# One hop of two counts fewer groups: 120 in 19 blocks instead of 124 in 20

## The chip, the cores and the metric

The kernel runs on one core of a Trainium2 chip. The metric is the device time of one execution in microseconds, the median of three runs. Engines are named as in the profile: PE is TensorE, PEld its weight loads, DVE is VectorE, ACT is ScalarE, POOL is GpSimd, SP is SyncE, which only issues DMAs here.

## What is computed

The reference is a graph network over 6250 nodes with 256 features and 100,000 edges, sorted by their target. First comes a gated message layer over the edges with a residual and a layer norm. Then two hops of normalised summing, then a linear layer and a log softmax, a residual and a layer norm. The hops are what matters here:

```
deg  = segment_sum(ones, col)                      # edges and a self loop per node
norm = rsqrt(deg)[row] * rsqrt(deg)[col]
for _ in range(2):
    h = segment_sum(h[row] * norm[:, None], col, num_segments=6250)
logits = h @ W.T + b
```

Since the edges are sorted by target, and the targets are drawn as the square of a uniform number, the first targets have many edges each and the last ones few.

## The kernel before

The 6250 nodes are 49 blocks of 128 rows (NB, L197), the edges 196 groups of 512 (NG, L192), each of four tiles of 128. After the edge stage, which ends at about 1490 us, come the two hops. A hop handles the edges in two ways.

The first 124 groups (DENSE, L21), 496 tiles, are counted. For a span of four target blocks a table `counts` is filled, with the number of edges from each source to each target, and a target block is then the product of its counts with all 49 blocks of rows (`parts`): 49 steps of one 512-column matmul each. The counts are the same in both hops. Hop one builds them and keeps 16 of the 20 blocks in DRAM (`counts_saved`); the last four stay in place. Hop two multiplies those four first and loads the others back into a ring of three slots (L828 to L840).

Building goes by entries, which are one, two or four tiles that share a window of targets. There are 460 entries. For each tile DVE writes two one-hot tables (`make_codes`, L2145), PE multiplies them into a PSUM bank (`build`, L1140), with one more small matmul for a source carried over from the tile before (L1154), and ACT copies the bank into `counts` (`evacuate`, L1565). Each copy waits for the one before it, since windows overlap. Entries of up to ten columns take one bank of four in turn; wider ones take two banks, so a build waits until the copy two entries back is done.

The other 72 groups (SPARSE, L212) are gathered. POOL fetches the rows of a group's 512 sources by four indirect DMAs into one of four slots (`gather`, L881), DVE makes one-hots of the targets (`hot_hop`), PE multiplies the two (`scatter_hop`, L1211; eight matmuls of 256 columns) and DVE adds the result into `agg` (`add_hop`). A slot is free once its group was scattered.

PE's order is written out ahead by planners. In hop one (`turns`, L160) every turn holds one scattered group, some entries to build and some steps, spread over eight places. An entry may be taken once the steps are done that free its blocks, and as long as the turn's cost stays under TENSOR_TURN (600) for PE and SCALAR_TURN (610) for ACT; what PE's cost leaves of its limit is filled with steps. So the two limits and the number of turns set how entries and steps are mixed. The 98 steps of the last two blocks come after the last turn, and the turning of the rows for hop two (`scale_row` and `lower_turned` on DVE, `upper_hop_rows` on ACT, stores to `hop_table1` by SP) runs beside them. POOL's gathers of hop two wait for these stores.

In hop two (`plan_last`, L588) PE does STEPS_AHEAD (110) steps before the first turn, the four blocks in place interleaved row by row; after it up to 19 steps a turn, fewer where a turn also holds a tile of the last stage (logits, softmax, norms).

At the start of the kernel DVE prepares the codes of all tiles and checks that the input fits the plan (`mark_covered`, `check_spans`), between the tiles of the first product.

Of the kernel before, what the change touches and what calls it, by code (L numbers as in the profile page):

```python
# [9 lines left out]
P = 128  # L10
# [22 lines left out]
STEP_COST, SCATTER_COST, TENSOR_TURN, SCALAR_TURN = 21, 100, 600, 610  # L33
LAST_COST, LAST_TURN, STEPS_AHEAD, SPREAD_FROM = 130, 500, 110, 14
# [23 lines left out]
class Dense:  # L58
# [7 lines left out]
    def __init__(self, nodes, edges, blocks):  # L66
        self.tiles = DENSE * TILES
# [8 lines left out]
        for k in range(SEGMENTS):  # L76
            self.first.append(0 if k == 0 else min(u for u, (n, many, _) in enumerate(self.units)
                                                   if self.upper[n + many] >= self.span * k))
            self.last.append(max(u for u, (n, _, _) in enumerate(self.units) if self.lower[n] < self.span * (k + 1)))
# [3 lines left out]
        self.blocks = BLOCKS * SEGMENTS  # L83
        self.steps = self.blocks * blocks
        self.per_block = blocks

# [45 lines left out]
    def touches(self, e):  # L132

        n, _, width = self.unit(e)
        return min((self.upper[n] + width - self.span * self.segment(e)) // P, BLOCKS - 1)
# [24 lines left out]
    def turns(self, groups):  # L160
# [3 lines left out]
        complete = [self.complete(m) for m in range(self.blocks - 2)]  # L164
# [13 lines left out]
        assert entry == self.entries and step == self.steps - 2 * self.per_block  # L178
# [8 lines left out]
def gnn_kernel(nc, x, src, dst, edge_attr, W1, b1, W2, b2, Wg, bg, gamma, beta, Wl, bl, out):  # L187
# [19 lines left out]
    ND, NE, NA, NM = plan.tiles, plan.entries, plan.tile_entries, plan.blocks  # L207
# [3 lines left out]
    DR = DENSE // 2  # L211
    SPARSE = NG - DENSE  # L212
    WIDEST = max(width for _, _, width in RUNS)
    PITCH = plan.span + WIDEST
    assert DENSE % 2 == 0 and (RUN + 1) * P < 2048 and plan.first[0] == 0 and SHARED < plan.first[1]
    assert all((end - first) % many == 0 for first, end, many, _ in plan.runs)
    assert all(w * NB <= 512 or w % 2 == 0 and w * NB <= 1024 for _, _, w in RUNS)
    entry_ends, step_ends = plan.turns(SPARSE)
# [5 lines left out]
    counts_saved = nc.dram_tensor("counts_saved", (NM - BLOCKS, P, NB, P), F16, kind="Internal").ap()  # L224

    with ExitStack() as ctx:
# [38 lines left out]
        ROW = 4 * ND  # L265


        def scratch(name, k, dt=F32):
            return at(name, 75264 + k * ROW if k < 3 else 99904 + (k - 3) * ROW, [P, ND], dt)

# [80 lines left out]
        covered = sb("covered", [P, 2])  # L351
# [4 lines left out]
        low_c = sb("low_c", [P, ND])  # L356
# [3 lines left out]
        first_of_hop = sb("first_of_hop", [P, SPARSE])  # L360
        next_of_hop = sb("next_of_hop", [P, SPARSE])

# [97 lines left out]

        HOP_PAIRS = (2 * PAIRED - DENSE) // 2
        assert 0 < 2 * HOP_PAIRS <= SPARSE

        def add_of(turn):

            return turn // 2 if turn < 2 * HOP_PAIRS else turn - HOP_PAIRS

        def opens_bank(turn):
            return turn == 0 or add_of(turn) != add_of(turn - 1)

        def closes_bank(turn):
            return turn == SPARSE - 1 or add_of(turn) != add_of(turn + 1)

        def adds_of(turns):

            return add_of(turns - 1) + closes_bank(turns - 1) if turns else 0

        def adds_through(turns):

            return add_of(turns - 1) + 1 if turns > 0 else 0  # L480

        def bank_of_turn(k, turn):

            n = add_of(turn)
            return 6 + n % 2 if k == 0 or turn < SPREAD_FROM else (6, 7, 0, 1)[n % 4]

        def turns_added(k, turn):

            return max([add_of(t) + 1 for t in range(turn)
                        if add_of(t) < add_of(turn) and bank_of_turn(k, t) == bank_of_turn(k, turn)], default=0)  # L490
# [63 lines left out]
        MIXED = (NM - 1) // CHUNK  # L554
        MIXED_FIRST, MIXED_END, LATEST = CHUNK * MIXED, CHUNK * (MIXED + 1), CHUNK * (NC - 1)
        turn_over = [(CHUNK * c, CHUNK * (c + 1)) for c in range(MIXED)] + [(MIXED_FIRST, NM - 2)]
        turn_over += [(NM, MIXED_END + CHUNK)] + [(CHUNK * c, CHUNK * (c + 1)) for c in range(MIXED + 2, NC - 1)]
        turn_over += [(LATEST, NB - 3), (NB - 3, NB), (NM - 2, NM)]
# [3 lines left out]
        assert MIXED_FIRST < NM - 2 and NM < MIXED_END and complete[MIXED] > DENSE >= complete[MIXED - 1]  # L562
# [4 lines left out]
        KEPT_BLOCKS = NM - BLOCKS  # L567
        late_blocks = list(range(KEPT_BLOCKS, NM)) + list(range(CHUNK * MIXED, KEPT_BLOCKS)) + list(range(CHUNK * MIXED))
        assert sorted(late_blocks) == list(range(NM)) and sorted(late_rows) == list(range(NB))

        def late_step(step):


            if step < BLOCKS * NB:
                return step % BLOCKS, step // BLOCKS
            return BLOCKS + step // NB - BLOCKS, step % NB

        def late_done(steps):
            return steps // NB if steps >= BLOCKS * NB else 0

        def late_bank(i):
            return i if i < BLOCKS else 4 + i % 2
# [5 lines left out]
        def plan_last():  # L588
# [3 lines left out]
            ends, halves = [STEPS_AHEAD], []  # L592
            for turn in range(SPARSE):
                tiles = 0
                while tiles < 2 and len(halves) < CHUNK * (NC - 1):
                    c = LAST[len(halves) // CHUNK]
                    if turn <= complete[c] - DENSE or dense_until(c) and (turn < 1 or late_done(ends[-2]) < dense_until(c)):
                        break
                    if tiles and ends[-1] < plan.steps:
# [3 lines left out]
                ends.append(min(plan.steps, ends[-1] + (LAST_TURN - SCATTER_COST - LAST_COST * tiles) // STEP_COST))  # L603
            assert ends[SPARSE - 2] == plan.steps
            assert len(halves) == CHUNK * (NC - 1)
            return ends, halves + list(range(2 * SPARSE, 2 * SPARSE + NB - len(halves)))

        late_ends, last_halves = plan_last()
# [90 lines left out]
        def _(sp):  # L699
# [103 lines left out]
            for m in range(KEPT_BLOCKS):  # L803
                j = m % BLOCKS
                sp.wait_ge(S["evac_done"], plan.complete(m) + 1)
                sp.wait_ge(S["column_added"], added(plan.complete(m) + 1))
                sp.dma_start(counts_saved[m], counts[:, 0:NB, P * j:P * (j + 1)]).then_inc(S[f"counts_kept{j}"], 16)
# [4 lines left out]
            def load_x3(q):  # L812
# [4 lines left out]
                else:  # L817
                    sp.wait_ge(S["h1_multiplied"], NM)
                sp.dma_start(last_rows(q), by_block(x3_saved, whole_rows(c))).then_inc(S[f"x3_moved{c}"], 16)

            sp.wait_ge(S["h0_multiplied"], NM)
# [3 lines left out]
            for kept in range(BLOCKS):  # L825
                sp.wait_ge(S[f"counts_kept{kept}"], 16 * (KEPT_BLOCKS // BLOCKS))
# [28 lines left out]
        def _(pool):  # L855
# [86 lines left out]
            for g in range(DENSE, NG):  # L942
                gather(hop_table[0], hop_rows, HOP_SLOTS, DENSE, "h0_gathered", (("h0_scattered", 1),), g)

            pool.wait_ge(S["hop_stored1"], 16 * all_turned)
            for g in range(DENSE, NG):
                gather(hop_table[1], hop_rows, HOP_SLOTS, DENSE, "h1_gathered", (("h1_scattered", 1),), g)
# [3 lines left out]
        def _(pe):  # L951
# [47 lines left out]
            def spread_bases():  # L999
# [8 lines left out]
                for bank, rows in ((6, min_rows), (7, span_rows)):  # L1008
                    last = nc.tensor.matmul(banks[:, bank, 0:ND], ones[0:DR, :],
# [1464 lines left out]
```

## Time and profile before

| | us |
|---|---|
| median of three runs | 2413.9 (2413.17 to 2414.51) |
| the profiled execution | 2411.79 |
| its span in the trace | 2409.7 |
| edge stage | to about 1490 |
| hop one, first scatter to last step | 1551 to 1996 |
| hop two, POOL's gathers | 2009 to 2376 |

The profile is of one execution. Busy time of an engine is a sum over its instructions, and a matmul that waits for its weights counts as busy. Waits name what released the engine. A turn is read in PE's timeline as the time from one group's first scatter to the next one's; turn 5 of hop one begins at 1589.14 us, turn 31 at 1741.23, turn 45 at 1828.12, and the steps behind the last turn at 1974.99.

### The profile page before, as it was taken

To read this page: it belongs to the slowest core of one execution; us is meant where nothing else is said; L and a number is where in the kernel's file an instruction comes from. 1 tells how busy PE (TensorE), PEld (TensorE's weight loads), DVE (VectorE), ACT (ScalarE), POOL (GpSimd) and SP (SyncE) were. 2 spreads that over 40 slices of the span, in tenths; PEclk is the share of its full clock that TensorE was granted. 3 is DMA by queue.
4 is the path that set the end of the run, shared out by engine and by line. 5 is a ranking of instruction groups with operands and counts; after the bars stand their busy time and mean duration, and the time that the engine had idled before them with its cause. 6 is when DMAs were issued, how large, how long until landed. Compare 5 with 4: busy or idle time off the path is not lost. (4 is left out here: it accounts for less than half of the span.)

```text
span 2409.7 us, 47693 instructions
## 1 busy us (share of the span) xinstructions
PE 2249.0 (93%) x15564; PEld 1767.6 (73%) x15564; DVE 1975.3 (82%) x4624; ACT 1650.2 (68%) x3212; POOL 1491.8 (62%) x1449
## 2 busy tenths in 40 slices
PE   7979999999999999999999996798999999999973
PEld 4469999999999999999999995244455554555542
DVE  4859999999999989989999999998888863436664
ACT  2168888888888889899998896467776741112233
POOL 0056777777666566566665653367667744777773
PEclk9989999999999999999999998799999999999986
DMA  6366666666666566666666652355666526776652
GB/s 231 134 183 192 192 189 190 188 191 174 177 177 177 173 175 188 189 174 194 190 191 184 187 174 86 105 137 145 178 167 171 159 81 203 261 256 207 197 157 86
DMA packets 276203, 422.36 MB, mean 175 GB/s; under 512 B 127666, under 2 KB 198596, under 8 KB 273908
## 3 DMA queue, kind: packets, MB, share of 16 engines
q0 software_dynamic: 90368, 281.11, 39.6%
q1 hardware_dynamic: 170076, 116.99, 16.2%
q10 hardware_dynamic: 15512, 21.17, 2.5%
q8 instruction: 131, 2.15, 0.4%
q14 instruction: 116, 0.95, 0.1%
HBM read 354.78 MB, written 64.37 MB: 174 GB/s over the span
## 5 line engine op out<-in xcount | busy, mean ns | idle before, releaser
L887 POOL DMA_INDIRECT gathered<-p_table,src_t x784 | 820.5, 1047 | 437.4 <-PE banks L1066 214.9
L887 POOL DMA_INDIRECT gathered<-hop_table,src_t x576 | 584.2, 1014 | 286.2 <-issue 156.8
L1089 PE MATMUL banks<-w_hi,hidden_hi 128*128 128x256 f32 x1568 | 460.1, 293 | 4.1 <-ACT banks L1470 3.6
L1089 PE MATMUL banks<-w_lo,hidden_hi 128*128 128x256 f32 x1568 | 442.3, 282 | 0.0
L1089 PE MATMUL banks<-w_hi,hidden_lo 128*128 128x256 f32 x1568 | 441.9, 282 | 0.0
L1585 ACT CAST counts<-banks 128x588 f32 (+4 forms) x460 | 309.5, 673 | 120.5 <-ACT counts L1585 55.8
L1953 DVE SCALAR_TENSOR_TENSOR hidden_lo<-banks,hidden_hi 128x512 fp32r<-128x512 f32 x392 | 267.4, 687 | 69.3 <-ACT hidden_hi L1456 67.9
L1089 PEld LDWEIGHTS banks<-w_hi,hidden_hi 128*128 128x128 f32 x1568 | 297.9, 190 | 8.3 <-ACT banks L1470 4.9
L1089 PEld LDWEIGHTS banks<-w_lo,hidden_hi 128*128 128x128 f32 x1568 | 298.7, 190 | 0.0
L1089 PEld LDWEIGHTS banks<-w_hi,hidden_lo 128*128 128x128 f32 x1568 | 297.9, 190 | 0.0
L1178 PE MATMUL banks<-parts,counts 128*128 128x512 f16 x980 | 291.4, 377 | 1.5 <-ACT counts L1585 1.4
L1973 DVE TENSOR_TENSOR msg_lo<-room,msg_hi 128x512 fp32r<-128x512 f32 x392 | 281.6, 718 | 10.1 <-ACT msg_hi L1463 10.1
L1965 DVE TENSOR_TENSOR room<-banks,gate 128x512 f32<-128x512 f32 x392 | 269.5, 687 | 11.7 <-issue 4.3
L1463 ACT CAST msg_hi<-room 128x512 fp32r<-128x512 f32 x392 | 244.2, 623 | 40.0 <-DVE room L1965 39.3
L1151 PE MATMUL banks<-codes,low_hot 128*128 128x294 f16 (+4 forms) x787 | 219.1, 335 | 52.8 <-DVE codes L2162 38.2
L1221 PE MATMUL banks<-gathered,hot_half 128*128 128x256 f16 x1152 | 221.0, 282 | 45.5 <-DMA gathered<-hop_table,src_t 45.4
L1456 ACT ACTIVATE hidden_hi<-banks 128x512 fp32r<-128x512 f32 x392 | 236.6, 604 | 2.0 <-PE banks L1066 1.8
L1221 PEld LDWEIGHTS banks<-gathered,hot_half 128*128 128x128 f16 x1152 | 112.1, 100 | 171.5 <-DMA gathered<-hop_table,src_t 56.9
L1470 ACT COPY banks<-bias_core 128x512 f32<-128x512 f32 x392 | 235.2, 600 | 0.0
L1066 PE MATMUL banks<-ident,gathered 128*128 128x128 f32 x1568 | 234.9, 272 | 0.0
L1066 PEld LDWEIGHTS banks<-ident,gathered 128*128 128x128 f32 x1568 | 196.2, 140 | 52.2 <-issue 0.4
L1487 ACT COPY banks<-gathered 128x512 f32<-128x512 f32 x392 | 218.5, 601 | 9.6 <-DMA gathered<-p_table,src_t 9.6
(218 smaller groups left out, 4971.2 us busy)
## 6 DMA issues: line engine op xcount, KB each, us to landing
ea<-in_edge_attr SPq DMA_DIRECT2D x196, 128.0 KB, 3.4
counts_saved<-counts SPq DMA_DIRECT2D x16, 1568.0 KB, 9.7
ring<-counts_saved SPq DMA_DIRECT2D x16, 1568.0 KB, 8.1
gathered<-p_table,src_t POOLq DMA_INDIRECT x784
p_table<-p_t ACTq DMA_DIRECT2D x48, 256.0 KB, 2.0
gathered<-hop_table,src_t POOLq DMA_INDIRECT x576, 3.6
hop_table<-parts SPq DMA_DIRECT2D x10, 896.0 KB
x_saved<-x_room SPq DMA_DIRECT2D x7, 896.0 KB, 6.1
```

Of the source, the lines that this page charges most:

```text
L887: pool.indirect_dma_start(out=rows[:, n % slots, j, :], out_offset=None, in_=table[:, :], in_offset=bass.IndirectOffsetOnAxis(ap=src_t[:, ...
L1066: last = nc.tensor.matmul(banks[:, k, turned_at(j)], gathered[:, s, j, columns], ident[:, :], start=False, stop=j == TILES - 1, is_transpo ...
L1089: last = nc.tensor.matmul(banks[:, 4 + half, j % 2 * H:(j % 2 + 1) * H], lhs, rhs, start=False, stop=n == len(products) - 1, skip_group_ch ...
L1178: last = nc.tensor.matmul(banks[:, 4 + m % 2, 0:H2], counts[:, b, P * (m % BLOCKS):P * (m % BLOCKS + 1)], parts[:, b, :], start=place_in = ...
L1221: last = nc.tensor.matmul(banks[:, bank_of_turn(k, turn), 0:H], hot_half[:, turn % HOT_TURNS * TILES + j, :], hop_rows[:, turn % HOP_SLOTS ...
L1456: nc.scalar.activation(hidden_hi[s][k], banks[:, k, :], ACT.Relu).then_inc(S["hidden_upper"], 1)
L1463: nc.scalar.copy(msg_of(msg_hi, s, half), msg_of(msg, s, half)).then_inc(S["msg_upper"], 1)
L1470: nc.scalar.copy(banks[:, 4 + half, :].rearrange("p (j n) -> p j n", j=2), bias_core.unsqueeze(1).to_broadcast([P, 2, H])).then_inc(S["cor ...
L1585: nc.scalar.copy(in_blocks_of(e, coming.pop(0) + shared, width - shared), product_of(e, int(shared))).then_inc(S["evac_done"], 1)
L1953: nc.vector.scalar_tensor_tensor(out=hidden_lo[s][k], in0=banks[:, k, :], scalar=0.0, in1=hidden_hi[s][k].bitcast(F32), op0=ALU.max, op1=A ...
L1965: nc.vector.tensor_tensor(msg_of(msg, s, half), banks[:, 4 + half, :].rearrange("p (j n) -> p j n", j=2), gate[s][:, 2 * half:2 * half + 2 ...
L1973: nc.vector.tensor_tensor(msg_of(msg_lo, s, half), msg_of(msg, s, half), msg_of(msg_hi, s, half).bitcast(F32), ALU.subtract).then_inc(S[f" ...
```

## The change

Hop one now counts 120 groups in 19 blocks and gathers 76; hop two counts 124 in 20 blocks and gathers 72, as before. What depends on the number (turns, pairs of turns, semaphore counts, masks of the last blocks) gets one value for each hop. The builds of the last 16 tiles, entries 444 to 459, move from hop one's turns to the beginning of hop two, and with them their codes on DVE and their copies on ACT, which now stand behind ACT's last piece of rows. Nine of them stand among the steps ahead of turn 0, five in turn 0 and two in turn 1. Their banks are 2, 3 and 4, 5 in turn. Hop two's first four blocks are now multiplied one after the other instead of interleaved, in two banks, and STEPS_AHEAD falls from 110 to 49. TENSOR_TURN falls from 600 to 535, LAST_TURN rises from 500 to 505. The waits that are new: build 445 waits for the last two blocks of hop one to be added, the first transpose of the last stage and SP's loads of the last weights wait for all copies.

```diff
-DENSE = 124
+DENSE = (120, 124)
+COUNTED = (19, 20)
-STEP_COST, SCATTER_COST, TENSOR_TURN, SCALAR_TURN = 21, 100, 600, 610
-LAST_COST, LAST_TURN, STEPS_AHEAD, SPREAD_FROM = 130, 500, 110, 14
+STEP_COST, SCATTER_COST, TENSOR_TURN, SCALAR_TURN = 21, 100, 535, 610
+LAST_COST, LAST_TURN, STEPS_AHEAD, SPREAD_FROM = 130, 505, 49, 14
+BUILDS_AHEAD, BUILDS_A_TURN = (0, 12, 28, 36, 44) + (49,) * 4, 5
...
+        self.early = min(e for e in range(self.entries) if self.unit(e)[0] == DENSE[0] * TILES)
+        self.steps = [counted * blocks for counted in COUNTED]
...
+        if e >= self.early:
+            assert wide
+            return [2, 3] if (e - self.early) % 2 == 0 else [4, 5]
         return [2 * (e % 2), 2 * (e % 2) + 1] if wide else [e % 4]
...
-            while entry < self.entries and self.free_after(entry) * self.per_block <= step:
+            while entry < self.early and self.free_after(entry) * self.per_block <= step:
...
         def late_step(step):
-            if step < BLOCKS * NB:
-                return step % BLOCKS, step // BLOCKS
-            return BLOCKS + step // NB - BLOCKS, step % NB
+            return step // NB, step % NB
...
-            for turn in range(SPARSE):
+            for turn in range(SPARSE[1]):
...
+                ready = NB * min([i for i in range(BLOCKS) if built_for(late_blocks[i]) > entries[-1]], default=LATE_BLOCKS)
+                on_tensor = SCATTER_COST + LAST_COST * tiles
+                entry = entries[-1]
+                while entry < min(NE, entries[-1] + BUILDS_A_TURN):
+                    on_tensor += int(plan.tensor_cost(entry))
+                    entry += 1
+                entries.append(entry)
+                ends.append(max(ends[-1], min(ready, ends[-1] + (LAST_TURN - on_tensor) // STEP_COST)))
...
             sp.wait_ge(S["h0_multiplied"], HOP_BLOCKS)
+            sp.wait_ge(S["evac_done"], NE)
...
                 wait_count(pe, S["evac_done"], plan.last_in_banks(e) + 1)
+                if e == EARLIER + 1:
+                    pe.wait_ge(S["h0_dense_added"], HOP_BLOCKS)
...
                     for step in range(STEPS_AHEAD):
+                        if step in BUILDS_AHEAD:
+                            build(EARLIER + BUILDS_AHEAD.index(step))
                         multiply_late(step)
-                for turn in range(SPARSE):
+                for e in range(EARLIER + BUILDS_AHEAD.index(STEPS_AHEAD), late_entries[0]):
+                    build(e)
...
-                for e in range(NE):
+                for e in range(EARLIER):
                     evacuate(e)
                 for piece in range(PIECES):
                     upper_hop_rows(piece)
+                if in_order:
+                    for e in range(EARLIER, NE):
+                        evacuate(e)
...
+                else:
+                    for n in range(2):
+                        for a in tile_entries[EARLIER + n]:
+                            make_codes(a + CODES_AHEAD)
                 for turn in range(HOT_TURNS - 1):
                     hot_hop(k, turn)
```

## Rows read from the trace of the kernel before

**Rows 1.** The page, section 4: the chain by line, shares of the span.
```profile
POOL gathered L887 11%; ACT counts L1585 5%; PE banks L1178 5%; PE banks L1151 2%; PE banks L1221 1%; DVE codes L2162 1%; DVE low_hot L2155 1%; ACTq L1585 0%; DMA gathered<-hop_table,src_t 0%; DVE hot_half L2194 0%; DVE counts L2176 0%; DMA hop_table<-parts 0%; PE banks L1154 0%; DVE agg L2184 0%; DVE carry L2159 0%
```

**Rows 2.** Stretches: length, busy PE, PEld, DVE, ACT, POOL (instructions), PE clock, DMA, GB/s.
```profile
1589.14:1741.23 152.09, 140.69 (x906) 70.98 (x905) 132.84 (x476) 114.05 (x188) 108.41 (x103) 1.00 0.58 154
1741.23:1828.12 86.89, 84.49 (x588) 46.40 (x586) 74.28 (x250) 67.80 (x98) 59.49 (x56) 1.00 0.68 177
1828.12:1974.87 146.75, 145.72 (x946) 83.43 (x944) 115.64 (x358) 93.86 (x117) 99.99 (x96) 1.00 0.49 132
...
2020.92:2302.90 281.98, 270.06 (x1490) 153.71 (x1489) 141.82 (x336) 52.67 (x120) 214.34 (x223) 0.99 0.67 222
...
1673.78:1684.48 10.70, 7.35 (x47) 2.58 (x44) 10.22 (x37) 8.40 (x15) 8.26 (x9) 1.00 0.33 97
```

**Rows 3.** ACT by line and form, 1589.14 to 1741.23: busy us, mean ns, idle before.
```profile
L1585 ACT CAST counts<-banks 128x490 f32 x109 | 66.6, 611 | 22.6 <-ACT counts L1585 15.4 <-PE banks L1154 7.1
L1585 ACT CAST counts<-banks 128x392 f32 x57 | 32.6, 572 | 10.2 <-ACT counts L1585 8.0 <-PE banks L1154 2.1
L1585 ACT CAST counts<-banks 128x588 f32 x22 | 15.2, 691 | 5.4 <-ACT counts L1585 3.8 <-PE banks L1154 1.6
```

**Rows 4.** ACT by line and form, 1741.23 to 1828.12.
```profile
L1585 ACT CAST counts<-banks 128x588 f32 x98 | 67.8, 692 | 19.1 <-ACT counts L1585 16.3 <-PE banks L1154 2.5 <-PE banks L1151 0.4
```

**Rows 5.** ACT by line and form, 1828.12 to 1974.87.
```profile
L1585 ACT CAST counts<-banks 128x686 f32 x74 | 57.1, 772 | 24.2 <-PE banks L1154 15.4 <-ACT counts L1585 8.6 <-issue 0.2
L1585 ACT CAST counts<-banks 128x784 f32 x40 | 34.8, 869 | 20.1 <-PE banks L1154 18.0 <-ACT counts L1585 2.1
```

**Rows 6.** Waits, 1589.14 to 1741.23: us in total, times, longest.
```profile
PEld banks L1151 <- ACT counts L1585: 31.9, 75, 2.2
```

**Rows 7.** POOL's timeline in hop two, first and last gather: start, us.
```profile
2009.04 0.94 POOL L887 DMA_INDIRECT gathered<-hop_table,src_t  x1 [42.79 <-DMA hop_table<-parts]
...
2375.18 0.95 POOL L887 DMA_INDIRECT gathered<-hop_table,src_t  x1 [0.30 <-issue]
```

**Rows 8.** PE's timeline at hop one's end: scatters, the last 98 steps, hop two's.
```profile
1973.90 1.26 PE L1221 MATMUL banks<-gathered,hot_half 128*128 128x256 f16 x10
1974.99 21.48 PE L1178 MATMUL banks<-parts,counts 128*128 128x512 f16 x98
1996.31 1.03 PE L1204 MATMUL banks<-parts,counts 128*128 128x512 f16 x4
```

**Rows 9.** PE's timeline: a build of width 16, and the step behind it.
```profile
1965.33 0.49 PE L1151 MATMUL banks<-codes,low_hot 128*128 128x392 f16 x2
...
1965.68 0.81 PE L1178 MATMUL banks<-parts,counts 128*128 128x512 f16 x3
```

**Rows 10.** PE's timeline: the last scatters before turns 20 and 21.
```profile
1673.67 0.38 PE L1221 MATMUL banks<-gathered,hot_half 128*128 128x256 f16 x2
...
1679.03 0.38 PE L1221 MATMUL banks<-gathered,hot_half 128*128 128x256 f16 x2
```

**Rows 11.** ACT's timeline: its last piece of rows for hop two.
```profile
2000.31 0.63 ACT L1553 ACTIVATE parts<-agg 128x512 f16<-128x512 f32 x1 [3.00 <-DVE agg L2184]
```

**Rows 12.** POOL by line, in hop one (1528 to 1970) and hop two (2009 to 2380).
```profile
L887 POOL DMA_INDIRECT gathered<-hop_table,src_t x288 | 304.6, 1058 | 156.0 <-issue 69.7 <-PE banks L1221 63.2 <-DMA hop_table<-parts 23.1
...
L887 POOL DMA_INDIRECT gathered<-hop_table,src_t x288 | 279.6, 971 | 130.2 <-issue 87.1 <-DMA hop_table<-parts 42.8 <-PE banks L1221 0.3
```

**Rows 13.** DVE's timeline at the setup: first and last of six mask instructions.
```profile
111.14 0.14 DVE L1782 TENSOR_SCALAR covered<-place 128x1 f32<-128x1 f32 x1
...
112.08 0.15 DVE L1785 TENSOR_SCALAR covered<-covered 128x1 f32<-128x1 f32 x1
```

**Rows 14.** The page, section 6: loads of the ring, KB each, us to landing.
```profile
ring<-counts_saved SPq DMA_DIRECT2D x16, 1568.0 KB, 8.1
```

**Rows 15.** DVE by line and form in hop one: the two code tables of a tile.
```profile
L2155 DVE TENSOR_SCALAR low_hot<-wide,low_c 128x128 f16<-128x128 f16 x550 | 148.9, 271 | 29.8 <-PE banks L1154 25.7 <-PE banks L1151 1.7
...
L2162 DVE TENSOR_SCALAR codes<-wide,code_c 128x784 f16<-128x784 f16 x40 | 17.5, 438 | 0.0
```

More of the change, by code:

```diff
@@ L163, in turns @@
         entry_ends, step_ends = [entry], [step]
-        complete = [self.complete(m) for m in range(self.blocks - 2)]
+        complete = [self.complete(m) for m in range(COUNTED[0] - 2)]
         for _ in range(groups):
@@ L177, in turns @@
             step_ends.append(step)
-        assert entry == self.entries and step == self.steps - 2 * self.per_block
+        assert entry == self.early and step == self.steps[0] - 2 * self.per_block
         return entry_ends, step_ends
@@ L206, in gnn_kernel @@
     plan = Dense(N, E, NB)
-    ND, NE, NA, NM = plan.tiles, plan.entries, plan.tile_entries, plan.blocks
+    ND, NE, NA = plan.tiles, plan.entries, plan.tile_entries
+    EARLIER = plan.early
     SHARED = plan.shared
@@ L596, in plan_last @@
                     c = LAST[len(halves) // CHUNK]
-                    if turn <= complete[c] - DENSE or dense_until(c) and (turn < 1 or late_done(ends[-2]) < dense_until(c)):
+                    if turn <= complete[c] - DENSE[1] or dense_until(c) and (
+                            turn < 1 or late_done(ends[-2]) < dense_until(c)):
                         break
-                    if tiles and ends[-1] < plan.steps:
+                    if tiles and ends[-1] < plan.steps[1]:
                         break
@@ L825, in _ @@
             for kept in range(BLOCKS):
-                sp.wait_ge(S[f"counts_kept{kept}"], 16 * (KEPT_BLOCKS // BLOCKS))
+                sp.wait_ge(S[f"counts_kept{kept}"], 16 * sum(place_of(m) == kept for m in range(KEPT_BLOCKS)))
             loaded = 0
@@ L1352, in _ @@
                     hop_anywhere(k)
-            for half in range(2 * SPARSE, last_half):
+            for half in range(2 * SPARSE[1], last_half):
                 last_stage(half)
@@ L1820, in check_spans @@
                         yield
-                accuse(ND - 1, ND, some[:, ND - 1:ND], plan.span * SEGMENTS, ALU.is_ge)
+                for dense, counted in zip(DENSE, COUNTED):
+                    accuse(TILES * dense - 1, TILES * dense, some[:, TILES * dense - 1:TILES * dense], P * counted, ALU.is_ge)
                 accuse(0, 1, least[:, 0:1], 0.0, ALU.is_gt)
@@ L1857, in decide @@
                     for e, end, firsts in plan.pieces(k):
-                        nc.vector.tensor_scalar(some[:, e:end], expected[:, firsts], plan.span * float(k), 0.0, ALU.subtract,
+                        nc.vector.tensor_scalar(some[:, e:end], expected[:, firsts], float(plan.base(k)), 0.0, ALU.subtract,
                                                 ALU.max)
@@ L2321, in hop @@
                     if turn and k == 1:
-                        for i in range(late_done(ends[turn - 1]), late_done(ends[turn])):
+                        for i in range(late_done(ends[turn - 1]) if turn > 1 else 0, late_done(ends[turn])):
                             add_dense(1, i)
@@ L2411, in hop_anywhere @@
                 else:
-                    for half in range(2 * SPARSE):
+                    for half in range(2 * SPARSE[1]):
                         last_stage(half)
@@ L2449, in _ @@
                 hop_anywhere(1)
-            for half in range(2 * SPARSE, last_half):
+            for half in range(2 * SPARSE[1], last_half):
                 last_stage(half)
```

304 lines of the change are left out of this document (167 added, 137 removed).

## The prediction

> **What bounds the kernel now.** I read the chain of waits first [rows 1]: after the edge stage it is made of POOL's gathers (11% of the span), ScalarE's copies of the counts (5%) and TensorE's products with them (5%). So two stages matter, and each has its own bound. Then the table by stretches [rows 2]. Hop one runs in turns; PE is busy for 140.69 of 152.09 us in turns 5 to 30, for 84.49 of 86.89 in turns 31 to 44, for 145.72 of 146.75 in the rest. That looks like PE all along, but busy PE includes waiting weight loads, so I read ACT by form in the same stretches. Turns 5 to 30 [rows 3]: 114.4 us busy, 27.2 us waiting for its own last copy (each copy waits for the one before it), 10.8 us for PE: together 152.4, the whole stretch. Turns 31 to 44 [rows 4]: 67.8 + 16.3 and only 2.9 us for PE, of 86.89. Here ACT's chain of copies sets the pace. In the last stretch it waits 33.4 us for PE [rows 5]; there PE sets it. PE's weight loads for the builds waited 31.9 us for ACT in the first stretch [rows 6]. Hop two is POOL's: 288 gathers from 2009.04 to 2375.18 [rows 7], 1.276 us apart, 5.10 us a turn. I follow hop one's end, which starts POOL, and then ask whether anything can hold POOL up.
>
> **Prices.** A step (one 512-column product) costs (1996.31 - 1974.99)/98 = 0.217 us; a turn's eight scatter halves 8 x 0.109 = 0.87 us (ten in 1974.99 - 1973.90) [rows 8]. A build of width 16 with its carry costs 0.35 us (1965.33 to 1965.68) [rows 9]; by columns 0.31 for width 14, 0.27 for width 12. A copy costs ACT, with its own 0.166 us of waiting (16.3 us over 98 copies), 0.692 + 0.166 = 0.858 at width 12, 0.938 at 14, 1.035 at 16 [rows 4, 5]. What ACT's chain does when PE has nothing to hold it shows in turn 20, which has no steps: seven copies, 5.36 us (1673.67 to 1679.03) [rows 10], though PE had 2.5 us of work (seven builds of 0.23 by columns and the scatters).
>
> **Hop one.** The sum of PE's work falls: 49 steps out (10.6), 16 builds out (5.6), four turns more (3.5): 12.7 us less. Whether that shows depends on where the planner takes it out. I worked both plans through from their constants. Up to turn 30 the entries are the same, turn for turn (57 to 246 in turns 5 to 30), since the limit for ACT, 610, is left; only the steps shrink, 263 for 305. So in the stretches that ACT paces, PE is given less beside the same ACT work, and the deficit is paid later.
> Turns 5 to 30: 42 steps less, 9.1 us. ACT's chain can't go below 114.4 + 27.2 = 141.6, so the gain lies between 0 and 9.1. Only where ACT waited for PE does it count: 10.8 us against 31.9 us the other way, a quarter. I take -2.5.
> Entries 246 to 346: before, 86.89 us and a third of a turn more, 88.8. After, it takes turns 31 to 47, with 218 steps for some 160, because entries now run ahead of the steps that free their blocks and are held: thirteen turns of seven entries, which ACT paces at 7 x 0.858 = 6.0 us (78.1), and four short ones of 2, 3, 3 and 1 entries with 17, 16, 16 and 19 steps, which PE paces (68 x 0.217 + 9 x 0.27 + 4 x 0.87 = 20.7). 98.8, so +10. Had PE and ACT overlapped without loss, it were PE's whole sum, 218 x 0.217 + 100 x 0.27 + 17 x 0.87 = 89.1, or +0.3: the two ends of this term. A turn lasts as long as the slower of the two, because builds have two or four banks and can't run ahead, so I take +10.
> The rest, from 1830.0 to 1974.99: 145 us before. After, 28 turns: twelve of six width-14 entries with 9 or 10 steps (ACT 6 x 0.938 = 5.63, PE 4.9): 67.5; three of five width-16 entries: 15.5; thirteen that PE paces, with 192 steps and 11 entries: 192 x 0.217 + 13 x 0.87 + 11 x 0.33 = 56.6; and some 2 us at the end, where turns with scatters alone must wait for gathers. 141.6, so -3.4 (down to PE's sum alone, 130.4, or -14.6).
> Hop one ends 4.1 us later. The 98 products behind the last turn, which hide the turning of the rows, stay as they are, and so does what follows up to POOL's first gather.
>
> **Hop two.** PE starts with 49 steps and nine builds before turn 0, where it had 110 steps. The builds add 16 x 0.35 = 5.6 us to PE. ACT's new copies stand behind its last piece of rows (2000.31, 0.63 us) [rows 11] and come 1.035 us apart; build 446, which needs the first of them, stands at step 28, 8 us after hop one's end, when it is done. The last four builds ahead go at ACT's pace. I get some 16 us from hop one's end to the first scatter: 2012.4 on the old clock, where the first gathers land at about 2016. Before, the first scatter came at 2020.92. So PE waits some 3 us, no gather slot is freed later, and POOL doesn't notice. From there to turn 57 PE has 931 steps (202), 7 builds (2.5), 58 turns (50.5) and 28 tiles of the last stage, at most 1.34 us each (the plan counts 130 for one and 21 for a step): 292 us against 58 x 5.10 = 296. It follows the gathers closely, with no lead, and the later tiles (turns 60 to 66 instead of 58 to 64) still end before the gathers do. New waits: SP waits for all copies before it loads the last weights and the ring; those weights are used some 80 us later. DVE makes two tiles of codes ahead of its first one-hots, about 1.4 us that PE's steps cover. POOL starts as late as hop one ends, and 366 us of gathers [rows 7] and the end behind them are unchanged.
> **What POOL pays.** A gather took 1058 ns in hop one and 971 in hop two [rows 12]; the difference, 288 x 0.087 = 25 us, goes with the 550 tiles of codes that DVE makes in hop one, 0.046 us a tile. Sixteen tiles in hop two: +0.7. The Trainium skill (SBUF — State Buffer, "SBUF: two separate sides") says that a VectorE instruction in a two-port mode holds the port by which POOL writes its descriptors, and that POOL then stands still for all of it. By these rows it is far less than that on the mean; what it would be in full is the last rival.
> **Setup.** Six more small DVE instructions for the two masks, 0.19 us apart (111.14 to 112.08 for six) [rows 13], and one more check. They lie between tiles that PE paces, which may hide them all: 0 to +1.2, I take +0.5.
> Sum: +4.1 + 0.7 + 0.5 = +5.3. The profiled execution took 2411.8 us (span 2409.7 and 2.1 around it), so 2417.1; the median of the runs is 2.1 above it: **2419 us**.
>
> **Rivals.** One: PE was the bound after all, and its removed work shows: -12.7 + 1.2 gives 2402. For it, PE's busy shares in rows 2; against it, rows 4, where ACT waits for PE for 2.9 of 86.89 us, and rows 10. Two: PE and ACT overlap half as well as they could, terms of about -4, +5 and -6 (-5, and +1.2 for the rest): 2410, and level up to 2418 with a little less of it. It decides at whether a short turn lets ACT catch up; rows 10 speak against, since its copies are started by PE in order. Three: hop two holds POOL up. The first load of the ring is asked for once the fourth block has taken 14 rows: step 56 in the old order, step 161 in the new one. It is used at step 196, now 35 steps and two scatters later, some 9 us; it takes 8.1 us [rows 14]. If PE stops there, it has no lead left. A gather of turn t+4 starts 20.4 us after that of turn t; scatter t is done some 13 us after it, so POOL waits from 7.4 us of lateness on. A stop of 15 us would cost 7.6: 2427. Against: the load's median, and PE's room of 4 us or more over the hop. Four: each code instruction in hop two stops POOL for as long as it lasts: 16 x (0.271 + 0.438) = 11.3 us [rows 15] for the 0.7, giving 2430; that is the Trainium skill's rule (same section) taken in full. Rows 12 price it at a sixteenth of that. That the change doesn't do what it says I rule out: the plans' ends are asserted.
> The clock changes nothing here: in turns 20 and 21 PE was busy 7.35 of 10.70 us and the granted clock stayed 1.00 (2.4 GHz) [rows 2], so ACT-paced turns cost none of it.
>
> **How the numbers follow.** Forecast 0.50 (2413 to 2425), rival one 0.20 (2398 to 2408), two 0.17, three 0.09, four 0.04. What a measurement of this kernel can tell from no change is about 0.2%, 4.8 us. Slower by more: most of the forecast (0.38) with three and four, 0.51. Same: rival two's 0.15 and 0.12 of the forecast, 0.27. Faster: rival one and the rest of two, 0.22. The range leaves out the low half of rival one and most of three and four: 2402 to 2426.
>
> **What would show it.** Turns of seven entries keep 5.4 us (width 10) and 6.0 us (width 12), with more of PE's builds waiting for ACT than now; short turns of 16 to 19 steps stand between them from turn 36 on. Entry 246 is reached at about the same time as now, entry 346 some 8 us later, hop one's last scatter some 4 us later. POOL's first gather of hop two moves by the same amount, and the gathers stay 1.276 us apart without a wait for PE. I am wrong if seven-entry turns shrink with their steps, if ACT's waits for PE vanish in the last stretch, or if POOL waits for scatters in hop two.

## The result, and the profile after

The changed kernel took 2420.31 us (median of 8 runs, 2418.69 to 2423.23), the kernel before 2412.05 us in 8 runs of the same kind. The ratio is 1.0036, 95% interval 1.0026 to 1.0045: some 8 us slower, where 5 us were forecast. The profiled execution took 2422.14 us with a span of 2420.2, and so lies 1.8 us above the median.

The chain of waits of the changed kernel, by line (shares of the span), answers to [rows 1]:

```profile
POOL gathered L926 8%; ACT counts L1634 8%; PE banks L1219 4%; PE banks L1245 2%; PE banks L1262 2%; DVE codes L2220 1%; PE banks L1192 1%; DVE low_hot L2213 1%; DMA gathered<-hop_table,src_t 1%; PE banks L1288 0%; ACTq L1634 0%; ACTq L1607 0%; DMA hop_table<-parts 0%; DVE hot_half L2252 0%; DVE counts L2234 0%
```

ScalarE's copies (counts, L1634) hold 8% of the path where they held 5%: hop one has moved further towards ACT. A turn begins at its group's first scatter. Counted so in both traces, turn 5 begins at 1589.14 us before and 1587.83 after, turn 31 at 1742.24 and 1741.04, turn 45 before at 1829.15, turn 48 after at 1841.82; the 1741.23 and 1828.12 of [rows 2] are the last scatters of turns 30 and 44, some 1 us earlier. Some lengths in the expectations below (106.4 and 89.2 us) were taken between other scatters and are up to 1 us off these. The table by stretches has the same columns as [rows 2] (length, then busy time and instructions of each engine, granted clock, DMA share, GB/s). First the changed kernel: turns 5 to 30; entries 246 to 346 (turns 31 to 47); the rest up to the last scatter; the products behind it.

```profile
1587.83:1741.04 153.21, 141.79 (x890) 69.36 (x889) 133.84 (x474) 114.86 (x189) 108.75 (x105) 0.99 0.57 153
1741.04:1841.82 100.78, 94.36 (x634) 52.40 (x633) 79.58 (x264) 69.11 (x100) 71.55 (x69) 1.00 0.64 169
1841.82:1981.89 140.07, 135.25 (x857) 75.05 (x856) 107.38 (x323) 77.83 (x98) 100.56 (x100) 1.00 0.52 141
1981.89:2003.05 21.16, 21.16 (x101) 9.61 (x99) 14.79 (x20) 10.45 (x7) 0.00 (x0) 1.00 0.45 151
```

The kernel before, by the same boundaries: turns 5 to 30, 31 to 44, and the rest.

```profile
1589.14:1742.24 153.10, 141.70 (x912) 71.57 (x911) 133.81 (x480) 114.81 (x190) 108.87 (x104) 1.00 0.57 153
1742.24:1829.15 86.91, 84.51 (x588) 46.42 (x587) 74.34 (x250) 67.80 (x99) 59.51 (x57) 1.00 0.69 178
1829.15:1974.99 145.84, 144.81 (x939) 82.93 (x938) 114.73 (x354) 93.10 (x116) 99.51 (x96) 1.00 0.49 132
```

Turns 5 to 30 took 153.10 us before and 153.21 after, although 22 products (4.8 us of PE) are gone from them: 305 were issued there, and now 283. Entries 246 to 346 took 88.9 us (turns 31 to 44 and a third of turn 45, 1.9 us) and now 100.78: +11.9. The rest took 143.9 and now 140.07: -3.8. In the long middle stretch PE is busy for 94.36 us, ACT for 69.11, and neither fills it. Its thirteen turns of seven entries, with 10 products each, take 6.18 us on the mean; the fourteen before, with 13 products each, took 6.21. So three products less shorten such a turn by nothing that can be seen, and the four short turns, 20.4 us, stand beside them. ACT by form in turns 5 to 30 (busy us, mean ns, idle before and what ended it), as in [rows 3]:

```profile
L1634 ACT CAST counts<-banks 128x490 f32 x109 | 66.6, 611 | 21.7 <-ACT counts L1634 16.0 <-PE banks L1195 5.7
L1634 ACT CAST counts<-banks 128x392 f32 x57 | 32.6, 572 | 10.1 <-ACT counts L1634 8.3 <-PE banks L1195 1.7
L1634 ACT CAST counts<-banks 128x588 f32 x23 | 15.9, 689 | 6.7 <-ACT counts L1634 3.9 <-PE banks L1195 2.8
```

Busy 115.1, own waits 28.2, waits for PE 10.2: again the whole stretch, as in [rows 3]. The wait for PE, which was to shrink with the products, is nearly as it was (10.8).

Hop two, POOL's first two gathers and its last (start, us, idle before and what ended it), which answer to [rows 7]:

```profile
2016.30 1.01 POOL L926 DMA_INDIRECT gathered<-hop_table,src_t  x1 [39.57 <-DMA hop_table<-parts]
2017.61 0.95 POOL L926 DMA_INDIRECT gathered<-hop_table,src_t  x1 [0.30 <-issue]
...
2385.65 0.95 POOL L926 DMA_INDIRECT gathered<-hop_table,src_t  x1 [0.30 <-issue]
```

The first gather comes 7.3 us later than before, the last 10.5, and the end behind it is 34.55 us away (34.52 before). The parts of the 10.5: turn 5 reached 1.3 us earlier, +0.1, +11.9 and -3.8 in the three stretches, -0.2 in the products behind, +0.5 up to the first gather, +3.2 between first and last gather.

Two of these are partly the draw of one execution. In thirteen profiles, of both kernels and of the variants below, turn 5 came anywhere between 1584.0 and 1593.1 us; of these, the three others with the change's own plan up to there had it at 1588.8, 1590.3 and 1593.1. And from first to last gather seven profiles with the change's hop two took 365.9 to 369.4 us (mean 367.9), of which the change's own is the longest; three with the old hop two took 366.1 to 368.1 (mean 366.9). Hop two's part is therefore nearer to +1 than to +3.

### The profile page after: what moved, and what is told of

Read it like the earlier page. It is cut to its first block and busy times, and to the rows that moved or that the text cites. A ratio compares the mean times of both kernels' runs of the same rounds, so it can differ in the third digit from the quotient of the medians.

```text
span 2420.2 us, 47704 instructions
## 1 busy us (share of the span) xinstructions
PE 2253.6 (93%) x15547; PEld 1766.0 (73%) x15547; DVE 1981.5 (82%) x4637; ACT 1650.3 (68%) x3212; POOL 1510.3 (62%) x1465
## 5 line engine op out<-in xcount | busy, mean ns | idle before, releaser
L926 POOL DMA_INDIRECT gathered<-hop_table,src_t x592 | 600.7, 1015 | 280.9 <-issue 164.5
L1634 ACT CAST counts<-banks 128x588 f32 (+4 forms) x460 | 309.4, 673 | 147.0 <-PE banks L1195 69.5
L1219 PE MATMUL banks<-parts,counts 128*128 128x512 f16 x931 | 284.6, 379 | 0.0
L1262 PE MATMUL banks<-gathered,hot_half 128*128 128x256 f16 x1184 | 226.1, 279 | 39.5 <-DMA gathered<-hop_table,src_t 39.2
L2252 DVE TENSOR_TENSOR hot_half<-wide,lo_t 128x512 f16<-128x512 f16 x148 | 101.7, 689 | 164.5 <-PE banks L1262 162.9
```

What stands on the lines that cost most here:

```text
L926: pool.indirect_dma_start(out=rows[:, n % slots, j, :], out_offset=None, in_=table[:, :], in_offset=bass.IndirectOffsetOnAxis(ap=src_t[:, ...
L1219: last = nc.tensor.matmul(banks[:, 4 + m % 2, 0:H2], counts[:, b, columns_of(m)], parts[:, b, :], start=place_in == 0, stop=place_in == NB ...
L1262: last = nc.tensor.matmul(banks[:, bank_of_turn(k, turn), 0:H], hot_half[:, turn % HOT_TURNS * TILES + j, :], hop_rows[:, turn % HOP_SLOTS ...
L1634: nc.scalar.copy(in_blocks_of(e, coming.pop(0) + shared, width - shared), product_of(e, int(shared))).then_inc(S["evac_done"], 1)
```

## Experiments: who paces hop one

The theory is the forecast's: in a turn of seven entries ScalarE's chain of copies sets the length, in a turn of many products TensorE does, and neither catches up in the other's turn. The rival is that TensorE's summed work is the bound.

**Fewer products.** Of blocks 0 to 9 of hop one only the first and last of the 49 products are issued (the rest of the product is left out):

```
+ if m < 10 and 0 < place_in < NB - 1:
+     return
```

> The changed kernel, but of each of hop one's blocks 0 to 9 only the first and the last of the 49 products are issued (the rest is left out): TensorE loses 470 steps of 0.217 us, 102 us, in turns 3 to 48; ScalarE's copies are all there. Theory (ScalarE paces the turns of seven entries): turns 31 to 35 keep 5.9 to 6.1 us; only the short turns 36, 39, 44, 47 and 48 fall, to POOL's 5.4 us or less, and turns 5 to 27 go from 5.65 to 5.4 us on the mean; hop one ends 6 to 12 us earlier, 2408 to 2414. Rival (TensorE's sum paces): every turn falls to POOL's pace, turns 31 to 35 to 5.4 us, and turns 5 to 48 from 258 to 238 us: 2398 to 2401.

Measured 2410.57 us, ratio to before 0.9996 (0.9986 to 1.0006), 10 us under the change. From its trace: turns 5 to 30; turns 31 to 47; of these, turns 31 to 35, and turn 36 alone; then PE's waits in turns 5 to 30 (us in total, times, longest).

```profile
1588.80:1740.38 151.58, 103.87 (x618) 40.11 (x617) 131.78 (x473) 114.39 (x189) 109.62 (x104) 0.94 0.58 155
1740.38:1830.27 89.89, 64.49 (x447) 32.83 (x445) 78.66 (x265) 69.50 (x101) 67.91 (x65) 0.94 0.70 183
1740.38:1769.65 29.27, 20.35 (x148) 10.13 (x146) 26.13 (x92) 23.40 (x35) 21.45 (x20) 1.00 0.53 141
1769.65:1771.89 2.24, 1.95 (x18) 1.28 (x17) 2.24 (x9) 1.77 (x3) 1.88 (x2) 1.00 0.98 235
```
```profile
PE banks L1192 <- ACT counts L1636: 41.2, 105, 2.6
```

Of 283 products in turns 5 to 30 ten are left. PE has lost 37.9 us of its 141.8 busy us there, and the stretch is 1.6 us shorter. The idle time has become waiting for ACT: 41.2 us where it was 8.4. PE's granted clock was 0.94 there on the mean, so part of what it kept ran slower; in turns 31 to 35 it was 1.00, and these turns keep 5.9 us each (29.27 for five; 29.68 with all products). It is the short turns that fall: turn 36 from 4.95 to 2.24 us, turns 39, 44 and 47 from 5.01, 4.98 and 5.47 to 3.19, 3.01 and 2.73, together 9.2 of the 10.9 us that turns 31 to 47 lose. That is the theory; the expectation that POOL would hold them at 5.4 us was wrong, as its gathers lie ready turns ahead.

**Narrower copies.** ScalarE copies 25 of the 49 columns a row for entries 246 to 345 (the other counts are left out), PE's work untouched:

```
+ if 246 <= e < 346:
+     to, of = to[:, 0:25], of[:, 0:25]
```

> The changed kernel, but ScalarE copies only 25 of the 49 columns a row for entries 246 to 345 (the other counts are left out), which takes some 0.30 us off each of these 100 copies; TensorE's work is the same. Theory (ScalarE paces the turns of seven entries): turns 31 to 48, 106.4 us after the change, fall to the next bound, TensorE's 4.9 to 5.5 or POOL's 5.4 us a turn: 96 to 99 us, and the kernel ends 8 to 10 us earlier, 2410 to 2413. Rival (TensorE's sum paces): turns 31 to 35 stay at 5.9 to 6.1 us and the time at 2419 to 2422.

Measured 2409.31 us, ratio 0.9990 (0.9980 to 1.0000), 11 us under the change. Turns 31 to 48, and ACT in them:

```profile
1743.31:1837.70 94.39, 92.73 (x662) 57.55 (x661) 81.77 (x275) 43.13 (x100) 73.15 (x70) 1.00 0.69 182
```
```profile
L1637 ACT CAST counts<-banks 128x300 f32 x100 | 43.1, 431 | 45.2 <-PE banks L1195 34.1 <-ACT counts L1637 9.9 <-PE banks L1192 0.9
```

These turns took 105.65 us with whole copies and 94.39 now; PE is busy for 92.73 of it, and it is ACT that waits for PE (34.1 us). So taking PE's work away from these turns or taking ACT's away each gives 11 us (94.76 us without the products). A stretch with one bound would answer to one of the two only. It answers to both since it is a string of turns with different bounds: the loss is in the alternation.

**The same in turns 16 to 30** (entries 140 to 245), where fewer products had given 1.3 us (88.7 for 90.0):

> The changed kernel with ScalarE copying only 25 of the 49 columns a row for entries 140 to 245 (the other counts are left out), in turns 16 to 30, which took 89.2 us after the change and 88.7 with nearly all products out. Theory (ScalarE's chain alone paces these turns): they fall to the next bound, between TensorE's 15 x 4.8 = 72 and POOL's 15 x 5.3 = 80 us, and the kernel takes 2405 to 2412 us. Rival (another engine, VectorE's codes or POOL's gathers, paces them, since neither fewer products nor the change's 42 steps less made them shorter): 88 to 90 us still, 2419 to 2422.

Measured 2410.77 us, ratio 0.9990 (0.9980 to 1.0000). The stretch, in which PE was busy for 82.58 of 89.99 us after the change:

```profile
1656.28:1732.06 75.78, 74.81 (x516) 42.37 (x515) 72.85 (x263) 42.69 (x107) 59.10 (x55) 1.00 0.69 182
```

90.0 us become 75.8, and now PE is busy nearly without a gap (74.81), at 5.05 us a turn. So neither POOL nor VectorE held these turns at 90 us, though VectorE, with 72.85 us, is now nearly as full as PE.

**The old kernel with narrower copies** for entries 246 to 345:

> The kernel before, with ScalarE copying only 25 of the 49 columns a row for entries 246 to 345 (the other counts are left out), 0.30 us off each. Theory (ScalarE paces turns 31 to 44 of the kernel before too): these 14 turns fall from 86.9 us to TensorE's 14 x (13 x 0.217 + 7 x 0.27 + 0.87) = 78 us, and the kernel takes 2401 to 2405 us. Rival (TensorE paced them before the change): nothing moves, 2410 to 2413.

Measured 2406.48 us, ratio 0.9971 (0.9960 to 0.9981). Turns 31 to 44 fell from 86.9 to 79.1 us, and PE is now busy in them without a gap (79.0): ACT paced them before the change too, by 8 us. The kernel gained 6.7 us, a little less than expected.

**One constant.** The limit for ScalarE's work in a turn, which the change left at 610, set to 560:

```
-STEP_COST, SCATTER_COST, TENSOR_TURN, SCALAR_TURN = 21, 100, 535, 610
+STEP_COST, SCATTER_COST, TENSOR_TURN, SCALAR_TURN = 21, 100, 535, 560
```

> The changed kernel with one constant moved: SCALAR_TURN 560 for 610, so that a turn takes six entries of width 12 (five of width 14) where it took seven (six), and the steps are spread evenly. Theory (ScalarE's chain of copies paces the full turns, TensorE the short ones, and the two don't lend each other time): a turn of six copies of 0.858 us takes 5.2 to 5.4 us instead of 6.0, the short turns of 15 to 20 steps nearly vanish; turns 28 to 48 took 128.5 us after the change and should take about 22 x 5.4 = 119; hop one ends 10 to 19 us earlier, the kernel takes 2402 to 2410 us. Rival (TensorE's summed work is the bound of hop one): no product and no build is removed, so nothing moves: 2418 to 2422. Rival (the added turns themselves, 3.5 us of scatters, are the whole loss): nothing moves either, since there are still 76.

Measured 2402.52 us, ratio 0.9963 (0.9949 to 0.9976): 18 us under the change with every product and build in place. Turns 31 to 35 took 5.2 us on the mean (25.8 for five), and the last scatter came 412.9 us after the first, not 431.3. The whole loss of the change in hop one, and more, hung on this limit. That the four added turns are the loss is ruled out: there are still 76.

**Both limits** (555 and 540), by which six entries stand beside 12 or 13 products in most turns of hop one's middle:

> The changed kernel with TENSOR_TURN 555 and SCALAR_TURN 540, which spreads six entries of widths 10 and 12 over 39 turns beside 12 or 13 steps and leaves no run of short turns. Theory (ScalarE paces full turns): entry 246 is reached five turns later than now, but turns are all near 5.1 to 5.4 us, where TensorE's 13 x 0.217 + 6 x 0.27 + 0.87 = 5.3 meets ScalarE's 6 x 0.858 = 5.15; hop one ends 17 to 25 us earlier than after the change, 2396 to 2403 us, under the kernel before. Rival (TensorE's summed work is the bound): 2418 to 2422, nothing moves. Rival (POOL's gathers, 4 x 1.35 = 5.4 us a turn, are the next bound): 76 turns can't go below 5.4 us each, 2403 to 2408.

Measured 2395.40 us, ratio 0.9933 (0.9919 to 0.9946); again, beside the kernels further down, 2395.72 and 0.9926 (0.9913 to 0.9940). Hop one from turn 5 to the last scatter, first with these limits, then with the change's:

```profile
1586.18:1956.88 370.70, 356.95 (x2396) 203.11 (x2395) 323.65 (x1077) 265.47 (x393) 277.29 (x272) 1.00 0.61 163
```
```profile
1587.83:1981.79 393.96, 371.30 (x2379) 196.72 (x2378) 320.73 (x1059) 261.81 (x387) 280.86 (x272) 1.00 0.57 153
```

Six entries more than the change has left at turn 5, and still 23 us less; PE's idle time fell from 23 to 14 us, and its busy time, in which a product waiting for its weights counts, by 14. The rival that POOL allows no turn under 5.4 us fell too: these 71 turns took 5.22 us each on the mean.

**The old kernel with its limit lowered** to 580, to see what of this is the change's and what the limit's:

> The kernel before with SCALAR_TURN 580 for 610 alone: turns 28 to 49 take six entries beside 14 steps instead of seven beside 13, so that ScalarE's 6 x 0.858 = 5.15 us meets TensorE's 14 x 0.217 + 6 x 0.27 + 0.87 = 5.5. Theory (each full turn lasts as long as the slower of the two): the old plan was nearly level already (6.2 us a turn of seven entries, of which TensorE had 5.6), so little is left to gain: 2406 to 2411 us where the kernel before takes 2411.4. If the limit alone were worth what it was worth after the change (18 us), the change would have gained nothing by itself: 2393 to 2397. Rival (TensorE's summed work): no move, 2410 to 2413.

Measured 2409.70 us, ratio 0.9983 (0.9974 to 0.9992). Lowering ACT's limit is worth 4 us there and 18 after the change, where both limits together give 25. The changed kernel with its best limits so far is 12 us (0.9933 against 0.9983) under the old one with its limit lowered. That the moved work by itself gains this much is not shown: after the change two limits were moved, before it one, and few values of either were tried.

## Experiments: hop two's gathers

In the change's hop two a gather takes 0.95 us, but some take up to 1.45. VectorE's one-hots and POOL's gathers at two places (start, us):

```profile
2112.04 0.69 DVE L2252 TENSOR_TENSOR hot_half<-wide,lo_t 128x512 f16<-128x512 f16 x1 [0.72 <-PE banks L1262]
...
2207.55 0.71 DVE L2252 TENSOR_TENSOR hot_half<-wide,lo_t 128x512 f16<-128x512 f16 x1 [2.39 <-PE banks L1262]
```
```profile
2112.14 1.42 POOL L926 DMA_INDIRECT gathered<-hop_table,src_t  x1 [0.30 <-PE banks L1262]
...
2207.53 0.95 POOL L926 DMA_INDIRECT gathered<-hop_table,src_t  x1 [0.30 <-issue]
```

A gather that starts 0.10 us after a one-hot has begun takes 0.47 us more; one that starts 0.02 us before costs neither itself nor the one-hot anything (0.95 and 0.71 us). All 288 gathers together took 8.5 us over 0.95 each: 6.4 those that began inside a one-hot, 2.3 those inside the last stage's x_rows sums, 0.2 those inside codes (the others took a little under 0.95). The 74 gathers that began beside none of the three, and had one begin later in their course, took at most 0.06 us more. If that is the rule, shorter instructions cost less:

```
+ for j in range(0, TILES, many):    # many = 2, then 1, in hop two
+     last = nc.vector.tensor_tensor(hot_half[:, first + j:first + j + many, :], ...)
```

> The changed kernel with the limits 555 and 540, and in hop two each turn's one-hot made by two VectorE instructions of 2 tiles instead of one of 4. In the traces so far a gather of hop two takes 0.95 us, and longer only where a VectorE instruction with both inputs in SBUF (the one-hot above all) is running as it starts: then it ends some 0.13 us less than the rest of that instruction later; 5 to 6 us a run go to the one-hots. Theory (a gather that begins waits for the end of the running instruction): half as long instructions make half the excess, -2 to -3 us: 2392 to 2394 us, the gathers' sum of excess over 0.95 us beside one-hots 2.5 to 3.5 us. Rival (the lock is per tile, or holds across both instructions): the excess stays at 5 to 6 us, 2394 to 2397.

> The limits 555 and 540 again, beside the two kernels with split one-hots on one chip, since their difference is near what a measurement can tell: 2395 to 2398 us where the kernel before takes 2411 to 2413; excess of hop two's gathers beside one-hots 5 to 7 us.

> The same with each one-hot of hop two made by two instructions. Theory (a gather that begins waits for the end of the VectorE instruction then running): excess beside one-hots 3 us as in the first run of it, and 3 us less in all than the same limits without the split. Rival (the first difference, 0.9915 against 0.9933, came from the chip): no difference over 1 us.

> The same with each one-hot of hop two made by four instructions of one tile, some 0.28 us each by the step from 0.69 us (four tiles) to 0.42 (two). Theory (a gather waits for the end of the instruction then running): the excess beside one-hots falls to 1.5 to 2.5 us and the time 1 us or more below the kernel with two. Rival (more instructions catch more gathers, and VectorE's one-hots come 0.4 us later): excess 3 us as with two, and no gain over it.

Measured: in two 2392.30 (ratio 0.9915, 0.9900 to 0.9931) and 2391.92 (0.9908, 0.9893 to 0.9923), in four 2388.93 (0.9900, 0.9885 to 0.9915), whole 2395.72 (0.9926). POOL's gathers and the one-hots in hop two (busy us, mean ns): whole, in two, in four.

```profile
L926 POOL DMA_INDIRECT gathered<-hop_table,src_t x288 | 282.4, 981 | 133.8 <-issue 85.6 <-DMA hop_table<-parts 46.4 <-PE banks L1262 1.8
```
```profile
L926 POOL DMA_INDIRECT gathered<-hop_table,src_t x288 | 276.2, 959 | 133.9 <-issue 85.6 <-DMA hop_table<-parts 46.4 <-PE banks L1262 1.8
...
L2254 DVE TENSOR_TENSOR hot_half<-wide,lo_t 128x256 f16<-128x256 f16 x140 | 53.1, 420 | 133.2 <-PE banks L1262 133.0
```
```profile
L926 POOL DMA_INDIRECT gathered<-hop_table,src_t x288 | 276.0, 958 | 132.6 <-issue 83.5 <-DMA hop_table<-parts 45.1 <-PE banks L1262 4.0
...
L2254 DVE TENSOR_TENSOR hot_half<-wide,lo_t 128x128 f16<-128x128 f16 x276 | 62.6, 287 | 131.8 <-PE banks L1262 131.5
```

The excess of gathers begun inside one-hots was 6.6 us whole (4.9 to 7.0 in the ten profiles with whole ones), 3.1 and 2.1 in the two runs in two, 2.3 in four. POOL's sum falls by 6.2 us at the first split, 4.5 of it beside one-hots and 1.5 beside the x_rows sums, which the split leaves alone, and by 0.2 at the second. From first to last gather it is 368.9, 362.7 and 362.5 us, and 364.0 in the other run in two, where seven runs with whole one-hots gave 365.9 to 369.4. The first split is worth 3 to 4 us, by the mechanism named. The second changes nothing that this mechanism can see; its 3 us in the median are within both intervals, and where they would come from stays open. With four instructions the kernel is the fastest of the study, 23 us under the kernel before.

## Why the prediction was right, and where not

The direction held, and so did the mechanism, turns that last as long as the slower of two engines; the sum was 5.3 for a measured 8.3, and its terms did not all hold. That 2419 lies 1.3 us from the median is partly luck: the loss came out 3.0 us larger than forecast, but the kernel before took 2412.05 us in its eight runs, 1.9 less than the median of three from which the forecast started.

**Turns 5 to 30: this step failed.** -2.5 was taken for the removed products, on the ground that ACT waited for PE for 10.8 us there and that a quarter of the products counted. Its count was wrong too: 283 products stand there for 305, 22 fewer and not 42 (and 198, not 218, beside entries 246 to 346), so the quarter is 1.2 us. Measured +0.1, and -1.6 us with nearly all products gone, 59 us of them at 0.217, of which a quarter would be 15. So the 10.8 us of [rows 3] are for the most part not time lost to products. The reason is argued and not shown: builds have two or four banks, so a copy waits for a build that itself waited for a bank, and where two engines hand the same buffers back and forth, a wait of the pacing engine for the other is part of the round trip. With nearly all products out ACT still waited 6.2 us for PE there, and more for its own copies (31.0 for 28.2).

**Entries 246 to 346: right, and a little small.** +10 was forecast, +11.9 came, not the +0.3 of PE's sum (which would be -4.0 with the 198 products). The short turns stood where they were forecast and took 20.4 us for 20.7; turn 36 took 4.95 us with 2 entries and 17 products in the plan. The full ones took 6.18 us for 6.0.

**The rest:** -3.4 forecast, -3.8 came. Together hop one's three stretches are +8.2 where +4.1 was forecast; of the 4.1 us between, 2.6 are the first term and 1.9 the size of the middle one, less 0.4 in the last.

**Turns 0 to 4** had no term, though they lose six products of 14. The change reached turn 5 1.3 us earlier in its profile; two of the other three profiles with its plan there reached it later than the kernel before.

**Hop two's start:** the first scatter was forecast 16 us after hop one's end with some 3 us of waiting behind; it came 19.9 us after (2003.05 to 2022.98), 17.3 of work and 2.65 of waiting for the gather. The first gather moved with hop one's end and 0.5 us more; that half microsecond had no term.

**The codes in hop two:** +0.7 forecast, 0.3 measured. Four gathers started beside codes or their one-hots. The fourth rival, 11.3 us for them, is refuted: codes cost next to nothing unless they run when a gather starts.

**The third rival** happened in small, and not by the ring's first load: PE passed step 196 without a stop. But in turn 37 PE's scatter waited for a gather issued at 2208.78, which landed 9.7 us later, while a load of the ring, one of saved rows and a store of results ran beside it. PE, gather and clock (the granted clock last but two):

```profile
2212.32 1.03 PE L1245 MATMUL banks<-parts,ring 128*128 128x512 f16 x4
2218.49 0.61 PE L1262 MATMUL banks<-gathered,hot_half 128*128 128x256 f16 x2 [5.14 <-DMA gathered<-hop_table,src_t]
2218.89 2.34 PE L1245 MATMUL banks<-parts,ring 128*128 128x512 f16 x5
...
2224.01 1.24 PE L1245 MATMUL banks<-parts,ring 128*128 128x512 f16 x5
```
```profile
2225.74 1.28 POOL L926 DMA_INDIRECT gathered<-hop_table,src_t  x1 [0.98 <-PE banks L1262]
```
```profile
2218.49:2223.50 5.01, 5.01 (x14) 2.09 (x15) 0.00 (x0) 0.00 (x0) 3.79 (x5) 0.50 0.85 277
```

PE stood for 5.14 us, then ran 5 us at 0.50 of its clock (1.2 GHz: five products in 2.34 us for 1.24), and POOL's next gather waited 0.98 us for its slot where 0.30 is usual. It cost POOL 0.7 us, and shows how the rival would have worked. "The clock changes nothing here" was said of hop one, and held there for the change. It does not hold when more is taken from PE: with fewer products the mean granted clock of turns 5 to 30 was 0.94.

**Setup:** 0 to +1.2 was forecast; the two added masks lengthen the gap between two tiles of p_t by 0.94 us (2.88 for 1.94), and the edge stage's first gather is not later (129.38 for 129.96).

**What does not add up:** hop one's three stretches, 0.4 us in the steps around them and 1 in hop two make 9.6 us, and the medians differ by 8.3. With the 1.3 us by which turn 5 came earlier in the one profile it would be 8.3, but the other profiles with that plan don't have them. 1 us stays open.

## What to carry to other kernels

When work is taken off one engine in a loop whose turns end with the slower of two, look turn by turn at which engine ends each: work removed from turns that the other paces is worth next to nothing (here 1.6 us of 59), and a planner that then makes up its budget in short turns of the other kind loses on both. After moving work, set the limits of both engines anew; one constant here, lowered by 50, gained twice what the change had lost. A pacing engine's waits for its partner aren't slack to be had unless a run with less work on the partner shows that they go.

## What the runs showed of the hardware

A gather issued by POOL is held up by certain VectorE instructions, and nearly always only by one that is already running as the gather starts. Of the changed kernel's hop two, 31 gathers began inside a one-hot; the 23 of them with over 0.2 us of it left took 0.28 us more on the mean, at most 0.50. Of 18 begun inside an x_rows sum, whose two inputs lie in SBUF, the 14 with over 0.2 us left took 0.16 more, and two begun inside codes 0.12; 30 that began inside the two agg instructions that read a bank, and 14 inside the statistics of x_rows, took no longer than alone. Begun inside a gather that is not being held, a one-hot takes its usual 0.7 us and the gather its 0.95. A gather can also be held by a one-hot that begins after it: at 2336.91 us of the whole-one-hot run beside the split ones, a gather began inside a scaling of x_rows with 0.18 us of it left, a one-hot began 0.10 us later, and the gather took 0.65 us more. The thirteen profiles have three such cases, all behind a scaling.

The Trainium skill (SBUF — State Buffer, "SBUF: two separate sides") states that a VectorE instruction with two SBUF inputs and a GpSimd one that reads SBUF lock each other out, whichever comes first, for its whole length. The one-hots agree with this where they come first: of the one at 2112.04, 0.59 us were left as the gather began, and the gather took 0.47 us more. Where the gather comes first the rows differ: the one-hot at 2207.55 began 0.02 us into a gather and took 0.71 us, so the gather keeps VectorE out for no time that can be seen here, and the measurement decides.
